# Half-array score tiles, a transposed expert product and a new order of the last layers, in an eight-layer kernel

**Trace summary.** One profiled execution on the slowest core, in us unless ns is written; L12 is line 12 of the kernel. 1 busy time (PEld: TensorE's weight loads), 2 busy tenths in 40 slices (PEclk: granted clock), 3 DMA queues, 4 the chain that ended last, 5 costly groups with the idle time before them and its releaser, 6 DMA issues.

```text
span 530.4 us, 8507 instructions
## 1 busy us (share of the span) xinstructions
PE 443.9 (84%) x2862; PEld 354.8 (67%) x2862; DVE 340.7 (64%) x1001; ACT 282.3 (53%) x573; POOL 144.5 (27%) x259
## 2 busy tenths in 40 slices
PE   4889899999998798889994899826779999999843
PEld 3677788887887666667783499714546777776721
DVE  1377766967877857788764112237756677998673
ACT  3355345565554346655661443114867778787453
POOL 6180010110110211114425100077442223342251
PEclk9899999999999999999996799958889999999655
DMA  8970000000000011000000323111000000000000
GB/s 315 413 284 2 1 1 1 2 0 1 1 2 1 1 56 65 1 1 11 19 13 25 100 62 110 34 40 30 11 1 2 2 0 1 2 1 1 2 0 40
DMA packets 7562, 21.93 MB, mean 41 GB/s; under 512 B 1264, under 2 KB 3553, under 8 KB 7265
## 3 DMA queue, kind: packets, MB, share of 16 engines
q1 hardware_dynamic: 6497, 19.30, 10.1%
q0 software_dynamic: 1024, 2.10, 1.3%
HBM read 14.52 MB, written 6.88 MB: 40 GB/s over the span
## 4 chain that ended last, share of the span: by engine, by line
PE 63%; DVE 13%; ACT 10%; issue 6%; POOL 6%; DMA 2%; POOLq 0%; DVEq 0%; ACTq 0%
PE bank L807 8%; PE bank L832 7%; PE bank L815 6%; PE bank L851 5%; PE bank L802 5%; PE bank L978 4%; PE bank L828 4%; PE bank L846 3%; PE bank L969 3%; PE bank L795 2%; PE bank L942 2%; PE bank L931 2%; POOL moe_rows L527 2%; PE bank L783 2%; PE bank L920 2%
## 5 line engine op out<-in xcount | busy, mean ns | idle before, releaser
L1190 DVE TENSOR_REDUCE mx<-bank 128x4 f32<-128x512 f32 x96 | 65.9, 687 | 46.8 <-PE bank L807 32.1
L478 POOL TENSOR_SCALAR rstd<-mv 128x1 f32<-128x1 f32 x48 | 10.1, 209 | 282.1 <-DVE mv L1150 280.9
L560 ACT ACTIVATE probT<-bank 128x512 f32<-128x512 f32 x96 | 57.0, 593 | 36.6 <-PE bank L815 35.7
L568 ACT ACTIVATE prob<-prob 128x512 f32<-128x512 f32 x96 | 60.1, 626 | 27.6 <-DVE prob L1194 26.8
L832 PEld LDWEIGHTS bank<-va,probT 128*128 128x128 f32 x512 | 64.8, 196 | 3.0 <-issue 2.9
L1194 DVE TENSOR_TENSOR prob<-bank,mx 128x512 f32<-128x512 f32 x96 | 65.2, 679 | 1.9 <-PE bank L815 0.9
L815 PEld LDWEIGHTS bank<-pack,prob 128*128 128x128 f32 x384 | 47.6, 146 | 27.5 <-issue 20.6
L832 PE MATMUL bank<-va,probT 128*128 128x9 f32 x512 | 63.1, 250 | 0.0
L815 PE MATMUL bank<-pack,prob 128*128 128x128 f32 x384 | 59.5, 278 | 3.8 <-ACT prob L568 1.3
L807 PE MATMUL bank<-kz,qz 128*128 128x512 f32 x64 | 33.2, 602 | 1.2 <-issue 1.0
L807 PE MATMUL bank<-moe_rows,qz 128*128 128x512 f32 x64 | 33.6, 607 | 0.1
(11 more groups left out here) (227 smaller groups left out, 965.2 us busy)
## 6 DMA issues: line engine op xcount, KB each, us to landing
yrows_d<-moe_rows SPq DMA_DIRECT2D x2, 1510.0 KB, 19.9
pack<-pack_d SPq DMA_DIRECT2D x5, 512.0 KB, 8.3
pack<-pack_d SPq DMA_DIRECT2D x1, 2112.0 KB, 15.0
expert<-experts_d SPq DMA_DIRECT2D x4, 514.0 KB, 9.4
pack<-experts_d SPq DMA_DIRECT2D x4, 514.0 KB, 4.3
xrows_d<-moe_rows SPq DMA_DIRECT2D x1, 1080.0 KB, 18.5
moe_rows<-xrows_d SPq DMA_DIRECT2D x8, 135.0 KB, 3.0
yrows_d<-o_n SPq DMA_DIRECT2D x8, 135.0 KB, 1.8
```

What stands on the lines that cost most here:

```text
L560: act.activation(dst, src, ACT.Identity if kw else ACT.Copy, **kw).then_inc(E[layer][name].sem, 1)
L568: act.activation(prob[:, g % 2, :], prob[:, g % 2, :], ACT.Exp, scale=float(DK0 if layer == A0 else DK) ** -0.5).then_inc(E[layer]["probs" ...
L1190: yield from do(dve.tensor_reduce(m, src, AX.X, ALU.max))
```

**Timings so far.**

| what | before |
|---|---|
| median of 3 runs | 535.89 us (535.21 to 536.66) |
| the profiled execution | 532.2 us, its span 530.4 us |
| PE busy | 443.9 us, 84% of the span, 2862 matmul instructions |
| VectorE (DVE) busy | 340.7 us, 64% |
| ScalarE (ACT) busy | 282.3 us, 53% |
| GpSimd (POOL) busy | 144.5 us, 27% |
| PE busy from 400 to 450 us | 47.80 of 50 us |
| ACT and DVE busy from 400 to 450 us | 40.54 and 35.23 us |
| PE busy from 500 us to the end | 11.99 of 30.40 us |

**Computes.**

```python
# x: 8 batches x 128 tokens x 128; each line adds to the residual stream x
x = x + tanh(g_xattn[0]) * attn0(ln(x), ctx)      # 16 heads of 64, causal and padding mask
x = x + tanh(g_ffn[0])   * swiglu_ternary(ln(x))
x = x + tanh(g_xattn[1]) * attn1(ln(x), ctx)      # 16 heads of 8, mask
x = x + tanh(g_ffn[1])   * moe(ln(x))             # 8 experts, top 2, 270 slots each, 512 hidden
x = x + tanh(g_xattn[2]) * attn2(ln(x), ctx)      # 1 head
x = x + tanh(g_ffn[2])   * gelu_ternary(ln(x))    # layernorm on the hidden values
x = x + tanh(g_xattn[3]) * attn3(ln(x), ctx)      # 16 heads of 8, biases
x = x + tanh(g_ffn[3])   * relu2_ternary(ln(x))   # rms norms, quantised activations
# moe: y = gelu(x_e @ W1[e] + b1[e]) @ W2[e] + b2[e], gathered back with two weights per token
```

**Patch.** Scores of A0: `kz` is no longer padded with zeros (its clearing goes too), and each head is one matmul of 64 partitions and 128 columns; heads on partitions 0 to 63 go to one bank and those on 64 to 127 to the other, in turns. Probabilities and outputs then lie in that order, and `pv` and `norm0` pick heads accordingly. MOE: the second product has the weights as the stationary side and 270 slots as columns, ScalarE copies it with its bias, and TensorE transposes it back one step later. The route weights' VectorE operations go behind MOE step 1, and their exponential ahead of the key and value copies of A3. The output is stored batch by batch. The `stages` of A2, F2, A3 and F3 are in another order.

```diff
-LAG = [3, 2, 3, 1, 2, 3, 3, 3, 3]
+LAG = [3, 2, 3, 1, 3, 3, 3, 3, 3]
-        + steps_of({A3: 8, A2: 0, F3: 12, F2: 4}))
+        + steps_of({A3: 8, A2: 0, F2: 4, F3: 12}))
 # sync
-            wait(sp, F3, "resid", Item(B - 1, B - 1))
-            sp.dma_start(out_d, col["x"]).then_inc(stored, 16)
+            for b in range(B):
+                wait(sp, F3, "resid", Item(b, b))
+                sp.dma_start(out_d[:, P * b:P * b + P], x_sb[:, b, :]).then_inc(stored, 16)
 # gpsimd
-                pool.memset(kz[:, k, :], 0.0).then_inc(cleared, 1)
-                A2: [[None], [(0, rs, A2)], [], [(0, fetch_ahead)]],
-                F2: [[(2, rs_hid), (0, rs, F2), None], [], [], [None]],
-                A3: [[(0, rs, A3), None], [], [], [(0, mask_keys, A3, kT_3)]],
-                F3: [[(0, rs, F3), None, None, (0, rms, 'quant', 1, qs, P, 'rq')],
-                     [None],
-                     [(1, weigh), None, None],
-                     [None, (1, rms, 'sumsq', 1, hs, F, 'rh')]],
+                A2: [[], [], [(0, rs, A2), (0, fetch_ahead), None], []],
+                F2: [[None], [None, (0, rs, F2)], [], [None, (1, rs_hid)]],
+                A3: [[(0, mask_keys, A3, kT_3), None, (0, rs, A3)], [], [], []],
+                F3: [[None, None, None],
+                     [(0, rs, F3), (0, rms, 'quant', 1, qs, P, 'rq'), None],
+                     [None, None, None],
+                     [(1, weigh), (1, rms, 'sumsq', 1, hs, F, 'rh'), None]],
 # scalar
-                for a in range(2):
-                    evac(kv[64 * a:64 * a + 64, 4 * c:4 * c + 4, a, :], src[64 * a:64 * a + 64], A0, "k_sb")
+                evac(kz[:, it.k, 512 * c:512 * c + 512], bank[R_BANK[0]][:, :], A0, "k_sb")
+            def yt_sb(it):
...
+                evac(yT[:, it.k, :], bank[O_BANK[it.k]][:, 0:SLOT], MOE, "yt_sb", bias=col["b2T"][:, it.b:it.b + 1])
             def route_exp():
-                kv3_sb()
                 act.wait_ge(route_dve, 1)
                 act.activation(w_tok[:, :, :], w_tok[:, :, :], ACT.Exp).then_inc(route_act, 1)
+                kv3_sb()
 # tensor
+            def row_scores0(it, c):
+                for a in range(2):
+                    claim(it, A0, f"s{2 * c + a}")
...
+                    pe.matmul(bank[S_BANK[a]][:, :].rearrange("p (h t) -> p h t", h=GH), identb[:, :],
+                              neg0[:, bass.ds(it.b, 1), :].to_broadcast([P, GH, P]), start=True, stop=False)
...
+                for t in range(4):
+                    cols = slice(512 * c + P * t, 512 * c + P * t + P)
+                    for a in range(2):
+                        rows = slice(64 * a, 64 * a + 64)
+                        mm_ = pe.matmul(bank[S_BANK[a]][:, P * t:P * t + P], qT[rows, it.k, cols], kz[rows, it.k, cols],
+                                        start=False, stop=(t == 3))
...
 # the second product of an expert
-                for c in range(SC):
-                    for t in range(FT):
-                        mm_ = pe.matmul(bank[O_BANK[it.k]][0:SP_, P * c:P * c + P], hT[:, it.k, t, SP_ * c:SP_ * c + SP_],
-                                        w[:, F + FT + P * t:F + FT + P * t + P], start=(t == 0), stop=(t == FT - 1))
+                for t in range(FT):
+                    wait(pe, MOE, "gelu", it, t + 1)
+                    mm_ = pe.matmul(bank[O_BANK[it.k]][:, 0:SLOT], w[:, F + FT + P * t:F + FT + P * t + P], hT[:, it.k, t, :],
+                                    start=(t == 0), stop=(t == FT - 1))
+            def y_back(it):
...
                 for c in range(SC):
+                    mm_ = pe.transpose(bank[R_BANK[1]][0:SP_, P * c:P * c + P], yT[:, it.k, SP_ * c:SP_ * c + SP_], ident)
-                A0: [[(1, scores, A0, 0), (2, probsT, A0, 2), (3, ot0, 1), (2, pv, A0, 1), (0, proj0, 'k', 0)],
-                     [(1, scores, A0, 1), (2, probsT, A0, 3), (0, proj0, 'k', 1), (3, y0), (2, pv, A0, 2), (0, xt, A0), (2, ot0, 0)],
-                     [(1, scores, A0, 2), (1, probsT, A0, 0), (0, proj0, 'v', 0), (0, proj0, 'q', 0), (2, pv, A0, 3)],
-                     [(1, scores, A0, 3), (1, probsT, A0, 1), (0, proj0, 'v', 1), (0, proj0, 'q', 1), (1, pv, A0, 0)]],
+                A0: [[(1, row_scores0, 0), (2, probsT, A0, 2), (3, ot0, 1), (2, pv, A0, 1), (0, proj0, 'k', 0)],
+                     [(2, probsT, A0, 3), (0, proj0, 'k', 1), (3, y0), (2, pv, A0, 2), (0, xt, A0), (2, ot0, 0)],
+                     [(1, probsT, A0, 0), (1, row_scores0, 1), (0, proj0, 'v', 0), (0, proj0, 'q', 0), (2, pv, A0, 3)],
+                     [(1, probsT, A0, 1), (0, proj0, 'v', 1), (0, proj0, 'q', 1), (1, pv, A0, 0)]],
-                MOE: [[(0, xt_e), (1, hidden, 'h0'), (1, hidden, 'h1'), (1, hidden, 'h2'), (1, hidden, 'h3'), (2, down)],
+                MOE: [[(0, xt_e), (1, hidden, 'h0'), (1, hidden, 'h1'), (3, y_back), (1, hidden, 'h2'), (1, hidden, 'h3'), (2, down)],
 # the same is done to ScalarE's, TensorE's and VectorE's lists for A2, F2, A3 and F3; VectorE's:
-                A2: [[(0, sum_stats)], [], [[(1, shift2), (0, ln, A2)], (2, norm2)], [None, (3, resid, A2), None]],
+                A2: [[(0, sum_stats)], [], [(1, shift2), (2, norm2), (0, ln, A2)], [(3, resid, A2), None, None, None, None]],
-                     [None, None, (3, resid, F2), (0, ln, F2)],
-                     [None, (2, hid2_ln)],
+                     [None, None, (3, resid, F2), None, (0, ln, F2)],
+                     [(2, hid2_ln)],
-                     [(1, shifted, A3, 0), [(1, shifted, A3, 1), (0, ln, A3)], None, (3, resid, A3)],
+                     [(1, shifted, A3, 0), (0, ln, A3), (1, shifted, A3, 1), None],
-                     [None, (2, norm, A3)]],
+                     [None, [(3, resid, A3), (2, norm, A3)]]],
```

More of the change, by code:

```diff
@@ L57 @@
 PACK_FFN = dict(gateT=F, upT=F, downT=F, fcT=F, projT=F, w1T=F, w2T=F, nw1=P, nw2=F)
-PACK_CTX = dict(ctx=N, b2bc=NE * P)
+PACK_CTX = dict(ctx=N, b2T=NE)
 PACKS = [PACK_FIRST, PACK_ATT0, PACK_REST, PACK_FFN, PACK_CTX]
@@ L297, in build @@
         y_out = o_n[:, :, 256:256 + SC * P]
+        yT = o_n[:, :, 256 + SC * P:256 + SC * P + SLOT]
         hT = kz[:, :, :].rearrange("p k (t n) -> p k t n", t=FT)[:, :, :, 0:SLOT]
@@ L332, in build @@
         E = {
-            A0: events(A0, **att, kps=2, k_sb=4, qps=2, q_sb=2, vps=2, v_sb=2, norm=2 * G, ot=2, ot_sb=2),
+            A0: events(A0, **att, kps=2, k_sb=2, qps=2, q_sb=2, vps=2, v_sb=2, norm=2 * G, ot=2, ot_sb=2),
             F0: events(F0, **ffn, gate=1, up=1, tanh=1, gate_sb=1, up_sb=1, quant=5, hid=7),
@@ L345, in build @@
         emptied = {
-            (A0, "xt"): ("xt_sb", 1), (A0, "k0"): ("k_sb", 2), (A0, "k1"): ("k_sb", 4), (A0, "q0"): ("q_sb", 1),
+            (A0, "xt"): ("xt_sb", 1), (A0, "k0"): ("k_sb", 1), (A0, "k1"): ("k_sb", 2), (A0, "q0"): ("q_sb", 1),
             (A0, "q1"): ("q_sb", 2), (A0, "v0"): ("v_sb", 1), (A0, "v1"): ("v_sb", 2), (A0, "ot0"): ("ot_sb", 1),
@@ L355, in build @@
             (ROUTE, "xt"): ("xt_sb", 1), (ROUTE, "lg"): ("lg", 2), (ROUTE, "places"): ("row", 1),
-            (MOE, "xt"): ("xt_sb", 1), (MOE, "y"): ("y_sb", 2),
+            (MOE, "xt"): ("xt_sb", 1), (MOE, "y"): ("yt_sb", 1), (MOE, "yb"): ("y_sb", 2),
         }
@@ L670, in gelu_e @@
                                    bias=expert[it.b % EXPERT_BUFS][:, F + t:F + t + 1]).then_inc(E[MOE]["gelu"].sem, 1)
+            def yt_sb(it):
+                if it.rep == 0:
+                    act.wait_ge(loaded[4], 16)
+                wait(act, MOE, "yb", it.back(2))
+                wait(act, MOE, "y", it)
+                evac(yT[:, it.k, :], bank[O_BANK[it.k]][:, 0:SLOT], MOE, "yt_sb", bias=col["b2T"][:, it.b:it.b + 1])
             def kv_sb(n, c):
@@ L717, in _ @@
                 ROUTE: [[], [], [(0, xt_sb, ROUTE)], []],
-                MOE: [[(1, gelu_e)], [], [], []],
-                A2: [[None, (1, xt_sb, A2)], [None, None, (2, probsT_sb2)], [(3, ot_sb, A2), (1, exps2)], []],
-                F2: [[None, None], [], [(1, gelu2), None], [(2, hT_sb2), (0, xt_sb, F2)]],
+                MOE: [[(1, gelu_e), (2, yt_sb)], [], [], []],
+                A2: [[None, None], [None, None, (1, xt_sb, A2), (2, probsT_sb2)], [(3, ot_sb, A2), (1, exps2)], []],
+                F2: [[None, None], [], [(1, gelu2), None, None], [(0, xt_sb, F2), (2, hT_sb2)]],
                 A3: [[(2, exps, A3, 3), None, (2, probsT_sb, A3, 2)],
-                     [(3, ot_sb, A3), None, (1, exps, A3, 0), (2, probsT_sb, A3, 3)],
-                     [None, (1, exps, A3, 1), (0, xt_sb, A3), (1, probsT_sb, A3, 0), (1, probsT_sb, A3, 1)],
+                     [(3, ot_sb, A3), None, (1, exps, A3, 0), (2, probsT_sb, A3, 3), None],
+                     [None, (1, exps, A3, 1), (1, probsT_sb, A3, 0), (0, xt_sb, A3), (1, probsT_sb, A3, 1)],
                      [(1, exps, A3, 2), (0, q_sb, A3)]],
-                F3: [[None, None, (1, relu3)], [None, (1, hid3)], [(2, hq_sb, F3)], [None, None, (0, xq_sb, F3)]],
```

(89 more changed lines are left out.)

10 lines of the change are left out of this document (4 added, 6 removed).

**Predicted.** TensorE was taken to set the pace in two of three touched stretches, the first attention's scores and the experts. Savings of 9 + 5.3 + 1 + 3 = 18 us off 535.9 us gave 518 us, range 504 to 530.

**Outcome.** The kernel now needs 3.4% less time.

The new kernel takes 514.69 us (median of 4 runs, 514.32 to 515.06) against 535.94 us before (4 runs, 535.21 to 536.66): 21.25 us less, a quotient of 0.960. The ratio given with the 95% interval is 0.9657 (0.9615 to 0.970); of 535.94 us that is 18.4 us (16.1 to 20.6). The kernel before wanders: in the later rounds its median was 535.44 and 532.9 us, its executions 530.16 to 536.66 us. Its profiled execution took 532.2 us, 3.7 us under the median, and that of the new kernel 514.63 us; so the two traces show 17.6 us. Ratios and their intervals leave out an execution that is more than 1.5% above its kernel's fastest; of those told here that is one of 535.03 us.

What follows compares the result with a forecast made beforehand.

Steps and rivals of the forecast that it cites:

- Score tiles: First attention's scores: 27.5 us of padded matmul path, 13.4 us if the array halves fully overlap; 9 us off expected.
- some loss: First attention's scores: time lost where whole-array and half-array matmuls follow each other; no separate size given.
- where it is behind: ScalarE in the first attention: losing two of four key copies a batch helps when ScalarE lags; no size given.
- Experts: Expert layer: transposed output product 4.3 us off, route weights moved about 2 us, extra copy and transpose cost about 1 us; net 5.3.
- the forecast's 1 us: Behind the last expert: the extra copy and transpose cost about 1 us.
- Store: End of the kernel: 3.1 us follow the last residual; with only one batch left to store, 1 us off.
- Order of the last layers: Last four layers, TensorE, ScalarE and VectorE nearly all busy in turns: 3 us off, wide margin, no term in the rows.
- The way to the other side: Halves don't overlap, array switches cost time, new order of last layers loses 8 us or more: 542 us; slower given 0.09.

**Why the prediction was right in sum, and where its terms were off.**

The forecast was 518 us, 504 to 530; measured were 514.69 us, from 535.94 us. The main cause of the 21.25 us is that three stretches of the chain of waits were shortened: the scores of the first attention, the experts and the last four layers. The score part alone (half-array matmuls, their new places, half as many key copies on ScalarE) took the kernel from 535.44 to 526.24 us (9.2 us), the experts' part alone from 532.9 to 527.09 us (5.8 us), and putting the old order of the last layers back into the new kernel cost 5.0 us (519.70 against 514.69 us). The batch-wise store was not run alone; in the traces the way from the last residual add to the end fell from 3.4 to 2.3 us, 1.1 us. Together they are 21.1 us. That this meets 21.25 us so closely is luck: the first term alone has an interval of 5 to 14 us, the two traces are 17.6 us apart, and the ratio given with the interval, 0.9657, stands for 18.4 us.

**Score tiles, 9 us forecast: 9.2 us measured, but not by the whole of the reason.** The forecast priced 64 padded matmuls of 0.43 us, all on the path, against half-array ones whose halves mostly overlap. The overlap was right: 16 instructions that alternate between the halves take 1.09 us, four matmuls on each half in turn 1.64 us, and with that order the kernel takes 525.26 us, 10.6 us more by the medians and 9.1 us by the ratios; 16 x 0.55 us in the chain are 8.8 us. The Trainium skill, in "TensorEngine Tiling (Array Packing)", section "Tiling Modes", says that different tiles can load weights and multiply in parallel; the traces agree, with a factor of 1.64 / 1.09 = 1.5 for two float32 half-array tiles of 128 columns, weight loads included. The same section says that changing the tiling mode drains the engine. No run here takes the switches away, but the chain shows that the group right behind a half-array group takes 0.10 to 0.20 us longer: 1.05 us for a value projection that takes 0.86 us where it follows other work, 0.59 instead of 0.44 us for four transposes, 0.32 instead of 0.22 us for the up projection. Whether that is the drain is not shown. The forecast expected "some loss" of this kind and gave it no size.

What the forecast missed is that a shorter matmul is not a shorter step. It took all eight batches' scores as path. While the first feed-forward layer runs beside the attention, a step is a loop: TensorE works from the output transposes to the product of head group 1, VectorE from there to the next output transposes. In the trace before, one such step:

```profile
123.04 0.62 PE bank L861 x4
...
135.75 0.84 PE bank L828 x8
...
137.75 0.88 PE bank L802 x4
...
143.51 0.61 PE bank L861 x4
```

TensorE's part is 13.55 us (123.04 to 136.59), VectorE's 6.92 us (to 143.51). The scores of group 1, at 137.75, run while VectorE is busy; it waits only 0.19 us for them, so a shorter matmul there saves no more than that. In the new kernel the parts are 13.63 us (116.35 to 129.98) and 6.64 us (to 136.62). So the step fell only from 20.47 to 20.27 us, although the scores with masks of a batch fell by 4.32 - 3.04 = 1.28 us, and TensorE's part did not get shorter at all. The alternation needs two groups at once and so brings the fourth group, 1.08 us, into TensorE's part, and the groups behind the half-array ones take longer. With the new places and the old padded matmuls TensorE's part was 14.65 us and VectorE's 6.63 us, a step 21.28 us, and the kernel took 540.93 us instead of 535.44 us: the places cost 5.5 us, and the half-array form with its key copies pays for it and more, 14.7 us from 540.93 to 526.24 us.

One thing was left without a number: the forecast said that ScalarE's two copies less a batch help "where it is behind", and added nothing for it. They took 3.5 us off the chain up to the fifth batch. No run separates them from the matmuls.

That the sum still came to 9.2 us rests on these copies, on the granted clock of the early steps (0.72 from 16 to 22 and from 63 to 69 us before, 1.00 after, about 3.1 us by the chain's pieces) and on the median of a time that wanders: its interval is 5 to 14 us, and the traces show 2.9 to 6.4 us up to the key product of the last attention. The low clock stood there in the kernel with the new experts alone too, and in none of the kernels with half-array scores; whether the change keeps it away is not shown. How much of the 9.2 us is the order of the work and how much the clock of each execution stays open.

**Experts, 5.3 us forecast net: 5.8 us measured.** The route weights' work off the path gave 2.0 us, as forecast. An expert fell from 4.70 to 4.24 us, 0.46 us and not 0.54 us, as the transposes back take 0.33 us and not 0.23 us. From the first to the last hidden product 31.8 us became 27.0 us, 4.8 us, where seven experts of 0.46 us are 3.2 us: the first two experts of the trace before ran at a granted clock of 0.83 (300 to 310 us), which the forecast did not count. Another kernel with the old experts ran them at 1.00, and the stretch from the key product to the first gathered sum took 56.0 us there, before 57.3 us, with the new experts 51.5 us; so the part itself is worth about 4.5 us. From the start of the last hidden product to the store of the last rows 7.75 us became 8.81 us, the forecast's 1 us.

**Store, 1 us forecast: 1.1 us by the trace.**

**Order of the last layers, 3 us forecast: 5.0 us measured.** This term had no row behind it and was too small. A chain of the old order would have shown part of it: in one step a residual add that TensorE waited for stood behind an operation of the quantisation in VectorE's queue, and TensorE was off the chain for 1.95 us; in the new order the step took 12.0 instead of 13.1 us. That operation took 1.00 us there, while GpSimd worked on a multiplication of 1.27 us, and 0.28 us in the new order, where the two do not meet. This was the step with the largest difference of five; together the five fell from 64.7 to 62.7 us, and the rest of the 5.0 us was not followed.

The way to the other side did not come: the halves overlap, and the new order saves.

**What to carry to other kernels.**

Before a matmul is priced by its chain time, look at the step as a loop of two in-order engines: only what stands between the other engine's release and the next wait for it counts, and regrouping for a faster form can move work from the free part of the loop into the tight one. Half-array matmuls pay when they alternate between the halves in program order; the same instructions in blocks of four cost 9 to 10.6 us here. When a change brings fewer copies along, count them too where the chain waits for them. When an order of queues is changed, print the chain of one step of the old order and look for a short operation behind a long one that another engine waits for, and see what other engines do while the long one runs.

**What the runs showed that was not expected.**

A saved wait did not stay saved. With VectorE's rounding of the last four ternary weight matrices moved from the first attention to the experts, three steps were 1.3 us shorter each; the kernel was 4.5 us ahead of the new one by 157 us of the span and 2.2 us behind it by 229 us. Its executions took 509.40 to 515.39 us, the median was 513.16 us. In that trace the granted clock was 0.50 from 205 to 210 us, right behind 5 us in which VectorE led the chain and TensorE was busy for 3.31 us. In the new kernel's trace it was 1.00 there, although TensorE was busy for only 3.52 of those 5 us, and it fell later:

```profile
215.00:225.00 10.00, 7.63 (x47) 5.88 (x46) 7.16 (x15) 3.52 (x8) 2.32 (x5) 0.90 0.00 0
225.00:235.00 10.00, 10.00 (x56) 7.86 (x56) 6.42 (x22) 4.17 (x10) 2.49 (x5) 0.76 0.01 2
```

So a low clock falls on different stretches of otherwise alike work. In these traces it came after TensorE was less busy, but not after every such stretch, and it is paid in the busy stretch that follows. The kernel before ranged from 530.16 to 536.66 us over its runs, which is more than the store is worth, and a gain of that size is better read from a trace than from one median. The Trainium skill, in "TensorE: Matmul & The Clock Gate", section "HAM oscillation — how this bites in real kernels", warns against gaps in TensorE's work for this reason; the traces agree in part: the 0.50 came behind a stretch with TensorE busy for 3.31 of 5 us, but 3.52 of 5 us in the new kernel was followed by another 10 us at 1.00.
